# First half's attention norm: scaled by ScalarE, finished by VectorE in two wide operations

## What was changed

For tiles 0 to 3 the order of the arithmetic changes. Before: centre and multiply with gamma (four operations on VectorE after unit 13), then multiply with `rstd` and add `xb` (four operations on VectorE after the last product with reciprocals). After: VectorE computes -mean x rstd for four tiles after unit 14; ScalarE scales and centres `hb` in place, four operations before it copies the last sums; VectorE multiplies 128x512 with gamma and adds `xb` in two operations ahead of the last reciprocals. Tiles 4 to 7 are as before.

```diff
@@ class ZNorm
-        super().__init__(c, tag, x, None, x_ready, ctx)
+        super().__init__(c, tag, x, None, x_ready, ctx, by_act=HALF_TILES)
+        self.zn_made = c.sem(f"{tag}_zn_made")
         self.att = att
...
+    def scalar_zn(self, act, t):
+
+        act.wait_ge(self.minus_mr_made, t + 1)
+        act.activation(self.x[:, t, :], self.x[:, t, :], ACT.Identity, bias=self.minus_mr[:, t:t + 1],
+                       scale=self.rstd[:, t:t + 1]).then_inc(self.zn_made, 1)
@@ Attention.scalar
                     self.scalar_job(act, j)
+        for t in range(HALF_TILES):
+            self.z_norm.scalar_zn(act, t)
         self.scalar_sums(act, UNITS - 1)
@@ Attention
+    def vector_first_x(self, dve):
+
+        tiles = slice(0, HALF_TILES)
+        zn = self.hb[:, tiles, :]
+        gamma = self.w["later"][:, LATER["gamma"]].rearrange("p (o f) -> p o f", o=1).broadcast_to([P, HALF_TILES, F])
+        dve.wait_ge(self.z_norm.zn_made, HALF_TILES)
+        dve.tensor_tensor(zn, zn, gamma, ALU.mult).then_inc(self.zg_made, HALF_TILES)
+        dve.wait_ge(self.xb_made, 1)
+        dve.wait_ge(self.zg_made, HALF_TILES)
+        dve.tensor_tensor(self.x[:, tiles, :], zn, self.xb[:, tiles, :], ALU.add).then_inc(self.x_out, HALF_TILES)
@@ Attention.vector
             if u == 13:
                 self.z_norm.vector_statistics(dve, 0, HALF_TILES)
-                for t in range(HALF_TILES):
-                    self.vector_centre(dve, t)
+            if u == 14:
+                self.z_norm.vector_minus_mr(dve, 0, HALF_TILES)
         self.vector_tail(dve, next_norm)
@@ Attention.vector_tail
         self.vector_add(dve, 2, 2)
+        self.vector_first_x(dve)
         job("sumsT", 4, 0)
...
         job("R", 4, 1)
-        for t in range(HALF_TILES):
-            self.vector_x(dve, t)
         next_norm.vector_statistics(dve, 0, HALF_TILES)
```

## What the kernel has to compute

```python
def attention(h, adj, ...):              # block 0, 4 heads of 32
    scores = clip(q @ k.T / sqrt(32), -10, 10)
    scores = where(adj == 0, -10, scores)    # softmax within each chunk of 128 keys
    out = (softmax(scores, -1) @ v) @ Wo.T + bo + h
    mu, var = mean(out), var(out)            # the "z norm" below
    return (out - mu) * rsqrt(var + EPS) * gamma + beta

def reference(x, adj, ...):
    x = x + attention(relu(layernorm(x)), adj, ...)
    x = x + elu(gat(relu(layernorm(x)), adj, ...))     # graph layer 1
    x = x + gat(relu(layernorm(x)), adj, ...)          # graph layer 2
    x = x + mlp_and_two_gats(relu(layernorm(x)), adj, ...)
    return x
```

## Where the time went without the edit

| what | value |
|---|---|
| median of 3 runs | 240.07 us |
| profiled execution, its time | 240.24 us |
| profiled execution, span of the slowest core | 238.4 us (cores 237.6 to 238.4) |
| PE busy | 219.6 us, 92% |
| DVE busy | 189.7 us, 80% |
| ACT busy | 164.6 us, 69% |
| POOL busy | 24.3 us, 10% |
| chain that ended last | PE 67%, DVE 14%, ACT 9%, issue 7% |

### Profiler output for the unedited kernel

The page is one execution under the profiler, slowest core; times in us unless marked ns, Lnnn a source line. Parts: engine busy times, 40 slices in busy tenths (PEclk is TensorE's granted clock), DMA queues, the critical chain, the costliest instruction groups (busy, mean ns, idle before and its releaser), DMA issues.

```text
span 238.4 us, 4712 instructions; the slowest of 8 cores (237.6 to 238.4 us)
## 1 busy us (share of the span) xinstructions
PE 219.6 (92%) x1706; PEld 169.4 (71%) x1706; DVE 189.7 (80%) x450; ACT 164.6 (69%) x300; POOL 24.3 (10%) x55
## 2 busy tenths in 40 slices
PE   6898999989989899899998799999999999989992
PEld 6643433435454597689996699988888888779991
DVE  2599897999999898799998999760596643799966
ACT  2248999687898374789976789966404423789993
POOL 1520012000001004100031000130000000000053
PEclk9999999999999999999999999999999999999998
DMA  5898464100024500000000000000000000000002
GB/s 126 249 320 264 126 176 129 52 3 0 3 88 119 149 3 0 0 3 0 3 3 0 0 3 0 3 3 0 1 3 0 0 3 0 0 0 3 1 3 88
DMA packets 4759, 11.46 MB, mean 48 GB/s; under 512 B 384, under 2 KB 2432, under 8 KB 4608
## 3 DMA queue, kind: packets, MB, share of 16 engines
q1 hardware_dynamic: 4736, 11.15, 16.0%
HBM read 10.63 MB, written 0.52 MB: 47 GB/s over the span
## 4 chain that ended last, share of the span: by engine, by line
PE 67%; DVE 14%; ACT 9%; issue 7%; POOL 1%; DVEq 0%; POOLq 0%; ACTq 0%
PE psum L959 12%; PE psum L617 11%; PE psum L591 6%; PE psum L1283 5%; PE psum L638 4%; PE psum L1311 3%; PE psum L1306 3%; PE psum L790 3%; PE psum L1323 3%; ACT att_wt L1368 3%; PE psum L629 3%; DVE att_wt L1481 2%; ACT gat_pr L499 2%; PE psum L985 2%; PE psum L1198 1%
## 5 line engine op out<-in xcount | busy, mean ns | idle before, releaser
L1481 DVE SCALAR_TENSOR_TENSOR att_wt<-att_wt,clip_high 128x1024 f32<-128x1024 f32 x32 | 37.7, 1220 | 3.0 <-ACT att_wt L1368 2.9
L1368 ACT ACTIVATE att_wt<-psum,bounds 128x1024 f32<-128x1024 f32 x32 | 34.0, 1116 | 6.4 <-PE psum L1283 6.4
L345 DVE CUSTOM_DVE_ANT_0 gat_t<-gat_y,gat_s2quarter 128x1024 f32<-128x1024 f32 x24 | 29.4, 1226 | 3.1 <-DVE gat_y L318 0.2
L959 PE MATMUL psum<-fc_H,clip_high 128*128 128x257 f32 x128 | 29.5, 380 | 0.0
L959 PEld LDWEIGHTS psum<-fc_H,clip_high 128*128 128x128 f32 x128 | 23.7, 190 | 3.2 <-issue 0.2
L318 DVE SCALAR_TENSOR_TENSOR gat_y<-gat_s2row,gat_H,nbias 128x1024 f32<-128x1024 f32 (+1 forms) x20 | 21.2, 1060 | 0.9 <-ACT gat_s2row L299 0.9
L499 ACT ACTIVATE gat_pr<-gat_t,gat_minus_max 128x1024 f32<-128x1024 f32 x16 | 18.4, 1151 | 3.1 <-DVE gat_minus_max L345 3.1
L1283 PE MATMUL psum<-att_qT,att_kT 32*128 32x256 f32 (+1 forms) x192 | 18.3, 480 | 1.8 <-ACT att_wt L1368 1.8
L140 POOL TENSOR_TENSOR ln_rstd<-ln_var_eps,minus_half 128x2 f32<-128x2 f32 (+1 forms) x13 | 10.3, 794 | 81.6 <-DVE ln_var_eps L127 81.6
L591 PE MATMUL psum<-ident,gat_pr 128*128 128x128 f32 x128 | 16.8, 274 | 1.3 <-ACT gat_pr L499 1.3
L903 ACT ACTIVATE fc_ev<-psum,fc_rden 128x256 f32<-128x256 f32 x8 | 3.8, 476 | 20.2 <-DVE fc_rden L851 20.2
(11 more groups left out here) (178 smaller groups left out, 421.7 us busy)
## 6 DMA issues: line engine op xcount, KB each, us to landing
adj<-in_adjT SPq DMA_DIRECT2D x8, 512.0 KB, 7.1
adj<-in_adj SPq DMA_DIRECT2D x8, 512.0 KB, 3.6
later<-in_later SPq DMA_DIRECT2D x1, 1418.5 KB, 13.4
x<-in_x SPq DMA_DIRECT2D x2, 256.0 KB, 3.8
out_x<-x SPq DMA_DIRECT2D x4, 128.0 KB, 1.9
first<-in_first SPq DMA_DIRECT2D x1, 257.0 KB, 4.9
```

The source lines that it names most:

```text
L345: dve.tensor_tensor_reduce(self.m["t"][:, t % 2, :], self.m["y"][:, t % 2, :], self.m["s2quarter"][:], -STEEP, HIGHEST, ALU.add, ALU.min, ...
L959: last = pe.matmul(self.acc(t), self.prT[:, j, t * P:(t + 1) * P], self.H[:, j, 2:W2 + 3], start=(j == 0), stop=(j == NT - 1))
L1368: act.activation(self.wt[:, u % WT_RING, 2 * p:2 * p + 2, :], self.scores[:, 2 * p:2 * p + 2, :], ACT.Exp, bias=self.w["minus_clip"][:], s ...
L1481: dve.scalar_tensor_tensor(out=wt, in0=wt, scalar=LOWEST_WEIGHT, in1=high, op0=ALU.max, op1=ALU.min).then_inc(self.wt_made, 1)
```

## Timing with the edit

New time over old: 0.9957, so close to no change.

The changed kernel takes 239.05 us (median of 5 runs, 238.84 to 239.25) against 240.07 us before (median of 5 in the same comparison), a ratio of 0.9957 with a 95% interval of 0.9946 to 0.9968: 1.02 us faster. The forecast was 239.4 us with a gain of 0.62, so the gain is larger than forecast by about 0.4 us. In a later comparison the same kernel had 0.9956 (0.9943 to 0.9969). In some executions of every kernel here the cores of one die show a lower granted clock (0.88 against 1.00, say) and the time is 18 us or more longer; these are left out of every time and ratio.

What follows compares the result with a forecast made beforehand. VectorE and TensorE were taken to set the pace in turns, with TensorE's fillers capping the gain: 240.07 - (0.36 + 0.26 = 0.62) gives about 239.4 us, between 238.8 and 240.1.

Steps and rivals of the forecast that it cites:

- the room ahead of the reciprocal: Before the reciprocal at 81.67: scalings run 77.9 to 79.6, wide operations to about 81.1, so the reciprocal stays in place.
- The way to a slower kernel: Late tiny operation, scalings hit the copy at 80.27, reciprocal about 0.9 us later: 240.4 us; slower by over 0.2%: 0.08.
- the early centrings are worth nothing in time: Removing four early centrings (about 1.05 us in line) only widens VectorE's idle before the reciprocal from 0.99 to about 2.0.
- VectorE's chain moves up by about 1.05 us: Without the four operations at 86.34, the next norm's statistics, square roots and ScalarE's scaling come 1.05 us earlier.
- how much of it TensorE can take: At the first turn and the one at 96.42, TensorE gains only its waits behind fillers: 0.36 + 0.26 = 0.62 us.

## Afterwards

### Why the gain was larger than forecast

**The words used here.** TensorE's "turns" are its transposes of the scaled tiles for graph layer 1: the first is that of tiles 0 and 1, the third that of tiles 4 to 7. Ahead of the first it does 16 "fillers", transposes of the identity whose result nothing uses, and eight more ahead of the third. Distances start at the "sums' transposes", those of the last softmax sums, which ScalarE copies for TensorE just before.

**What it was, in one number.** The four narrow operations that write x for tiles 0 to 3 stood between the last product and the statistics of the next norm, 1.05 us in a row on VectorE (from 86.34 to 87.39 us), and the chain through statistics, GpSimd's power and ScalarE's scaling to TensorE's turns hung on them. Moved ahead of the last reciprocals and otherwise untouched, with nothing else of the change, they gave a ratio of 0.9948 (0.9931 to 0.9966), 239.0 us; the full change gave 0.9957 and 239.05. With the wide operations in the old place, and the rest of the change kept, the ratio was 1.0025. The cause of the gain is the place, not the form.

**Right: the room ahead of the reciprocal.** The forecast put ScalarE's four scalings into its idle 2.29 us and the two wide operations into VectorE's gap ahead of the last reciprocal. The wide operations end at 80.68 us and the reciprocal at 81.09 still waits 0.41 us for TensorE; the scalings leave ScalarE 0.76 us idle. The way to a slower kernel, scalings that run into the copy of the sums, did not come about. The forecast let the scalings end 0.7 us before that copy, near the 0.76 measured.

**Right: the early centrings are worth nothing in time.** The forecast gave them no share in the gain. Their removal freed 1.05 us of VectorE, but from the z norm's statistics to the sums' transposes it took 8.90 to 8.91 us with and without them. TensorE is busy there: after its idle 0.36 us at 75 to 76 us it runs with no idle time listed up to its 0.22 us ahead of these transposes. With them gone and the wide operations in the old place, the kernel was slower than before by a ratio of 1.0025 (1.0014 to 1.0037): two dependent wide operations take 1.54 us up to the statistics, four independent narrow ones 1.05. The removal is not even needed to make room for the narrow operations, which fitted into the idle 0.99 us ahead of the reciprocal with the centrings in place. The wide pair with its 1.5 us is longer than that; whether it would have fitted with the centrings in place was not run.

**Right: VectorE's chain moves up by about 1.05 us.** ScalarE's scaling of tiles 4 and 5 starts 14.47 us after the sums' transposes before (95.48 - 81.01) and 13.49 after (93.92 - 80.43), 0.98 sooner. The missing 0.07 is spent ahead of it, between the last reciprocal and the two small operations that split it into a high and a low part (the second of them, a subtraction, starts 0.61 us after the reciprocal before, 0.68 after); with the narrow operations in that place it was 0.61 again.

**Wrong: how much of it TensorE can take.** The forecast took the idle times shown ahead of TensorE's turns, 0.36 and 0.26 us, as all that could be won, and summed them to 0.62. The step that failed is this size. A group's listed end is that of its last matmul, and the next one can start before it. The two traces show it with the same instructions: eight fillers are listed with 1.04 us, yet in the kernel after the turn begins 0.88 us behind their start (93.99 to 94.87), and 16 fillers are listed with 1.91 us and followed after 1.74 (88.52 to 90.26). So each wait of before was really 0.16 or 0.17 us longer than the idle shown:

- first turn: from the start of 16 fillers 2.27 us before (89.03 to 91.30), 1.74 after, a gain of 0.53 instead of 0.36;
- third turn: from the start of eight fillers 1.30 us before (95.12 to 96.42), 0.88 after, a gain of 0.42 instead of 0.26;
- between the two, ScalarE's first copy of the graph layer's transposed rows came behind ScalarE's own scalings of tiles 0 to 3 (it starts at 91.83 with no idle time ahead of it), and after the change it waited only for the turn: from the first turn to the product that follows it was 0.95 us (91.30 to 92.25), now 0.86 (90.26 to 91.12), a gain of 0.09 that the forecast did not have.

Less the 0.07 ahead of the fillers: 0.53 + 0.42 + 0.09 - 0.07 = 0.97 us, the difference between 15.41 and 14.44 us from the sums' transposes to the third turn. With the narrow operations moved instead, the 0.07 was not lost, and that distance was 14.37, 1.04 us less. The measured 1.02 us in time agrees within its interval.

The Trainium skill's "Perfetto Trace Analysis", section "Tensor Engine Instruction (MATMUL, LD_WEIGHTS)", says that for TensorE the profiler estimates the end from the instruction's size instead of observing it. The Trainium skill's "TensorE: Matmul & The Clock Gate", section "Step-by-step: what each phase is for", adds that the drain of one matmul overlaps the fill of the next. The trace agrees with the overlap: 1.04 us listed, 0.88 us to the next start. How far the listed end is from the real one no run here shows.

**Were TensorE's fillers a cap at all?** Barely. The forecast said that TensorE can't take all of VectorE's 1.05 us; it took 0.97 with the whole change and 1.04 with the narrow operations moved alone. After the change, ScalarE's tiles 4 and 5 are ready at 94.80 us and the fillers let the turn in at 94.87. With half of the fillers taken out, the third turn came 14.40 us behind the sums' transposes instead of 14.44, with 0.70 us of idle TensorE ahead of it. TensorE's own run and VectorE's chain end at nearly the same moment, so either would have limited the gain to about 1.0 us. The chain of waits of the changed kernel runs through the fillers alone and doesn't show this tie. That kernel with half of the fillers took 0.6 us longer than the changed one all the same, outside this stretch, by late last stores on three cores in one trace and a core with a late load in the other; the cause of that is open.

### What to carry to other kernels

Look for idle time of an in-order engine ahead of a wait that another engine sets, and move finished-but-parked work from the tail into it before changing its form: here four instructions in another place gave all of the gain, and the wide form with help from ScalarE gave nothing more. To price a wait on TensorE, measure from start to start and compare with a place, in this trace or another, where the same instructions are followed without a wait; idle time behind the listed end is too short. Compare distances between marks on one core, since the cores' own offsets (0.7 us here) are nearly as large as the effect.

### What the runs showed of the hardware

- Behind a run of 128-column transposes, the listed end lies 0.16 to 0.17 us past the moment at which the next matmul can start (1.04 listed against 0.88 for eight; 1.91 against 1.74 for 16).
- The second wide 128x512 operation on VectorE, which reads what the first wrote, started 0.81 us after it (79.18 to 79.99); other operations behind one that they read started 0.72 to 0.73 us after it, and independent ones of this size 0.60 to 0.61. Four independent 128x128 operations took 1.05 in a row. The wide pair was thus slower than the four here (1.54 against 1.05 us up to the dependent statistics). The Trainium skill's "VectorE: DVE Perf Modes", section "The TRN2 errata — SBUF-src ops pay a fixed extra latency per instruction", gives (N+151)/0.96 for an fp32 addition of two tensors; by that an estimated 0.69 us at 512 elements, and the traces agree with 0.68 to 0.69.
- Half of the fillers cost 0.6 us without moving the third turn later, or the last products against it: ratio 0.9983 (0.9974 to 0.9992) against 0.9956 (0.9943 to 0.9969), with stores of 2.9 us instead of 1.8 to 2.1 on the slowest core of one trace. It is not shown why.
